# Four reorderings in a four-layer graph-attention kernel: PE fillers, two masks on TensorE, rows by pairs on ScalarE, one exponent earlier

## What was changed

Five things are edited. (1) `WARM 4` and `WARM 2` (products into the free bank 7) are put into two places of the opening, and the fillers at the entries of layers 2 and 3 are changed. (2) Steps 8 and 9 of both GAT layers join `FUSED`. (3) The rows of the second halves of layers 2 and 3 (`ACT_ROWS`) are centred by ScalarE instead of VectorE. (4) For these two halves (`BY_PAIRS`) the statistics, the transposes and the rectifying go two tiles at a time, in layer 2 also the value projection and its gating. (5) In the steps, `Z 10` goes ahead of the first division and `Z 15` ahead of `ELU 0`. The waits on semaphores are counted anew to suit.

```diff
@@ -57,10 +57,11 @@
 DVE_LOW0 = (9, 10, 12, 13, 15)
 DVE_LOW1 = (22, 24, 25, 28, 29, 30, 31)
 AW = 2 * (DH + 1)
-ACT_ROWS = ((2, 0),)
+ACT_ROWS = ((2, 0), (2, 1), (3, 1))
+BY_PAIRS = ((2, 1), (3, 1))
 DVE_MASK = ()
 POOL_TILES = (2,)
-FUSED = (0, 1)
+FUSED = (0, 1, 8, 9)
 Z_PLACES, P_PLACES = 12, 8
 S1_ROW0, S1_ROW1 = DK, 3 * DH
...
@@ -86,8 +87,8 @@
 
     put(("LN", 0, 0), ("LN", 0, 1), ("NR", 0, 0), ("T", 0, 0), ("QK", 0, 0, 0), ("QK", 0, 1, 0))
     put(("NR", 0, 1), ("MASK", 0), ("QL", 0, 0, 0), ("T", 0, 1), ("TURN", 0), ("MASK", 1), *s1(0, 0, 0, 0), ("QK", 0, 1, 1))
-    put(*s1(0, 0, 1, 0), ("TURN", 1), ("MASK", 2), ("MASK", 3), *s1(0, 0, 3, 0), ("TURN", 3), ("SET1",))
-    put(*s1(0, 0, 0, 1), *s1(0, 0, 1, 1), *s1(0, 0, 2, 0), ("TURN", 2), *s1(0, 0, 3, 1), ("V", 0, 0), *s1(0, 0, 2, 1))
+    put(*s1(0, 0, 1, 0), ("TURN", 1), ("MASK", 2), ("MASK", 3), *s1(0, 0, 3, 0), ("WARM", 4, 7), ("TURN", 3), ("SET1",))
+    put(*s1(0, 0, 0, 1), *s1(0, 0, 1, 1), ("WARM", 2, 7), *s1(0, 0, 2, 0), ("TURN", 2), *s1(0, 0, 3, 1), ("V", 0, 0), *s1(0, 0, 2, 1))
     put(("QK", 0, 0, 1), ("QL", 0, 1, 0), ("WARM", 2, 7), ("M", 0, 0), ("VL", 0, 0), ("QL", 0, 1, 1), ("WARM", 3, 7))
     put(("QL", 0, 0, 1))
     put(("MASK", HT))
@@ -171,13 +172,14 @@
     for layer in (2, 3):
         g = [[[("G", layer, hf, t, kh) for t in range(HT)] for kh in range(2)] for hf in range(2)]
         if layer == 2:
-            put(("LN", 2, 1), ("WARM", 12), ("NR", 2, 1), ("T", 2, 1), ("WARM", 3), *g[0][0][2:], g[1][0][0], ("V", 2, 1))
+            put(("LN", 2, 1), ("WARM", 12), ("NR", 2, 1), ("TP", 2, 1, 0), ("TP", 2, 1, 1), ("WARM", 2), *g[0][0][2:], g[1][0][0],
+                ("VP", 1, 0), ("VP", 1, 1))
             put(("SC", 2, 1), ("SA", 2, 0), ("V2", 0), ("LN2", 1), *g[1][0][1:3], ("WARM", 13), ("SV", 2, 1), ("SB", 2, 1))
             put(("WARM", 13), ("N2", 1), *g[0][1], ("V2", 1), ("C", 2, 0), g[1][0][3], ("CM", 2, 0), ("CB", 2, 0))
         else:
             put(("T", 3, 0), ("WARM", 9), ("ELU", 1), ("LN", 3, 1), ("NR", 3, 1), ("SC", 3, 0), ("V", 3, 0), ("SV", 3, 0))
-            put(("T", 3, 1), ("SB", 3, 0), ("VC", 3, 0), *g[0][0][0:3], ("WARM", 2), ("SC", 3, 1), ("SV", 3, 1), ("WARM", 1))
-            put(("SB", 3, 1), ("SA", 3, 0), g[0][0][3], ("V", 3, 1), *g[0][1], ("WARM", 2), ("C", 3, 0), g[1][0][0])
+            put(("TP", 3, 1, 0), ("TP", 3, 1, 1), ("SB", 3, 0), ("VC", 3, 0), *g[0][0][0:3], ("WARM", 6), ("SC", 3, 1), ("SV", 3, 1), ("WARM", 2))
+            put(("SB", 3, 1), ("SA", 3, 0), g[0][0][3], ("V", 3, 1), *g[0][1], ("WARM", 5), ("C", 3, 0), g[1][0][0])
             put(("CM", 3, 0), ("CB", 3, 0), ("VC", 3, 1))
         steps = 2 * T
 
@@ -193,10 +195,10 @@
         ahead[6] = exponent(7) + g[1][1][2:3]
         ahead[7] = g[1][1][3:4] + [("C", layer, 1)]
         ahead[8] = exponent(8) + exponent(9)
-        ahead[10] = [("DIV", layer, 0, 0), *exponent(10), ("DIV", layer, 0, 1), *exponent(11), *exponent(12)]
+        ahead[10] = [*exponent(10), ("DIV", layer, 0, 0), *exponent(11), ("DIV", layer, 0, 1), *exponent(12)]
         ahead[11] = [("POS", 0)] * (layer == 2) + exponent(13)
         ahead[12] = exponent(14)
-        ahead[13] = [("ELU", 0)] * (layer == 2) + exponent(15)
+        ahead[13] = exponent(15) + [("ELU", 0)] * (layer == 2)
         ahead[15] = [("LN", 3, 0), ("NR", 3, 0)] * (layer == 2)
         for s in range(steps + LAG):
             put(*ahead.get(s, ()))
@@ -206,8 +208,8 @@
                 put(("AV", layer, s - LAG))
             if s == 0:
                 put(("CM", layer, 1), ("SA", layer, 1))
-            if s == T:
-                put(("CB", layer, 1))
+            if s == (T if layer == 2 else T + 1):
+                put(("CM", layer, T), ("CB", layer, 1), ("CM", layer, T + 1))
         put(("DIV", layer, 1, 0), ("DIV", layer, 1, 1))
         if layer == 2:
             put(("POS", 1))
...
@@ -568,13 +587,29 @@
                     last = pe.transpose(bk[:, tile_cols(n)], hn[:, hf * HT + n], ident_f[:])
                 last.then_inc(wk_full, 1)
 
+            def transpose_pair(layer, hf, pair):
+                bk = take("TP", layer, hf, pair)
+                for n in range(2):
+                    t = hf * HT + 2 * pair + n
+                    pe.wait_ge(ln_ready, HT * (nth("NR", layer, hf) - 1) + 2 * pair + n + 1)
+                    last = pe.transpose(bk[:, tile_cols(n)], hn[:, t], ident_f[:])
+                last.then_inc(wk_full, 1)
+
+            def project_pair(hf, pair):
+                bk = take("VP", hf, pair)
+                pe.wait_ge(h_ready, turned(2, hf, pair))
+                for n in range(2):
+                    last = pe.matmul(bk[:, tile_cols(n)], h_t[:, tile_cols(hf * HT + 2 * pair + n)], w_sb["v2"][:],
+                                     start=(n == 0), stop=(n == 1), skip_group_check=True)
+                last.then_inc(wk_full, 1)
+
             def project_qk(layer, i, hf):
                 bk = take("QK", layer, i, hf)
...
@@ -748,9 +783,10 @@
             def score_columns(layer, hf):
                 bk = take("SC", layer, hf)
                 pe.wait_ge(folded, 1)
-                pe.wait_ge(h_ready, nth("T", layer, hf))
                 pair = w_s2[:, 4:6] if layer == 2 else w_s3[:]
                 for n in range(HT):
+                    if n % 2 == 0:
+                        pe.wait_ge(h_ready, turned(layer, hf, n // 2 if (layer, hf) in BY_PAIRS else 1))
                     last = pe.matmul(bk[:, 2 * n:2 * n + 2], h_t[:, tile_cols(hf * HT + n)], pair, start=(n == 0),
                                      stop=(n == HT - 1), skip_group_check=True)
                 last.then_inc(wk_full, 1)
...
@@ -887,9 +927,10 @@
 
             def negative_rows(layer, hf):
 
-                act.wait_ge(var_ready, nth("LN", layer, hf))
                 for n in range(HT):
                     t = hf * HT + n
+                    if n % 2 == 0:
+                        act.wait_ge(var_ready, counted(layer, hf, n // 2 if (layer, hf) in BY_PAIRS else 1))
                     act.activation(hn[:, t], x_sb[:, t], ACT.Identity, bias=mean_var[:, hf, n, 0:1], scale=-1.0)\
                         .then_inc(ln_ready, 1)
 
@@ -897,6 +938,11 @@
                 bk = full("T", layer, hf)
                 sign = -1.0 if (layer, hf) in ACT_ROWS else 1.0
                 act.activation(h_t[:, cols_of(hf)], bk, ACT.Relu, scale=sign).then_inc(h_ready, 1)
+
+            def rectify_pair(layer, hf, pair):
+                bk = full("TP", layer, hf, pair)
+                at = hf * HALF + pair * 2 * P
+                act.activation(h_t[:, at:at + 2 * P], bk[:, 0:2 * P], ACT.Relu, scale=-1.0).then_inc(h_ready, 1)
 
             def high_qk(layer, i, hf):
                 bk = full("QK", layer, i, hf)
...
@@ -1049,13 +1097,16 @@
 
             def norm_stats(layer, hf):
                 wait_rows(dve, layer, hf)
-                for n in range(HT):
-                    last = dve.bn_stats(stats[:, hf, n], x_sb[:, hf * HT + n])
-                last.then_inc(stat_s, 1)
-                dve.wait_ge(stat_s, nth("LN", layer, hf))
-                for n in range(HT):
-                    last = dve.bn_aggr(mean_var[:, hf, n], stats[:, hf, n])
-                last.then_inc(var_ready, 1)
+                pairs = 2 if (layer, hf) in BY_PAIRS else 1
+                for pair in range(pairs):
+                    tiles = range(pair * 2, pair * 2 + 2) if pairs == 2 else range(HT)
+                    for n in tiles:
+                        last = dve.bn_stats(stats[:, hf, n], x_sb[:, hf * HT + n])
+                    last.then_inc(stat_s, 1)
+                    dve.wait_ge(stat_s, counted(layer, hf, pair if pairs == 2 else 1))
+                    for n in tiles:
+                        last = dve.bn_aggr(mean_var[:, hf, n], stats[:, hf, n])
+                    last.then_inc(var_ready, 1)
 
             def norm_rows(layer, hf):
                 if (layer, hf) in ACT_ROWS:
...
@@ -1170,6 +1221,18 @@
                 dve.wait_ge(gate_s, hf + 1)
                 for n in range(HT):
                     t = hf * HT + n
+                    last = dve.scalar_tensor_tensor(out=raw[:, t], in0=bk[:, tile_cols(n)], scalar=gate[:, t:t + 1],
+                                                    in1=shifted[:, t], op0=ALU.mult, op1=ALU.add)
+                last.then_inc(raw_ready, 1)
+
+            def gate_pair(hf, pair):
+
+                bk = full("VP", hf, pair)
+                dve.wait_ge(shift_ready, 1)
+                dve.wait_ge(folded, 1)
+                dve.wait_ge(gate_s, hf + 1)
+                for n in range(2):
+                    t = hf * HT + 2 * pair + n
                     last = dve.scalar_tensor_tensor(out=raw[:, t], in0=bk[:, tile_cols(n)], scalar=gate[:, t:t + 1],
                                                     in1=shifted[:, t], op0=ALU.mult, op1=ALU.add)
                 last.then_inc(raw_ready, 1)
```

(33 more changed lines are left out.)

## The program it belongs to

```python
# layer 2 (layer 3 is the same without gates, inner norm, residual and elu)
h = layernorm((x * node_weights + node_bias + x) @ W) * gamma + beta
s1, s2 = h @ a1, h @ a2
e = leaky_relu(s1[:, None] + s2[None, :], 0.2)
att = softmax(where(adj > 0, e, -9e15), axis=-1)
out = elu(att @ h + h)
```

## Where the time went without the edit

| what | us |
|---|---|
| median of three runs | 220.06 |
| the profiled execution's own time | 218.77 |
| its span, first to last instruction, slowest core (core 6) | 217.0 |
| spans of the other cores | 215.6 to 216.6 |
| TensorE busy | 186.9 (86%) |
| VectorE busy | 172.2 (79%) |
| GpSimd busy | 127.2 (59%) |
| ScalarE busy | 104.8 (48%) |

### Profiler output for the unedited kernel

The page is one execution under the profiler, slowest core; times in us unless marked ns, Lnnn a source line. Parts: engine busy times, 40 slices in busy tenths (PEclk is TensorE's granted clock), DMA queues, the critical chain, the costliest instruction groups (busy, mean ns, idle before and its releaser), DMA issues. The chain is left out here.

```text
span 217.0 us, 4945 instructions; the slowest of 8 cores (215.6 to 217.0 us)
## 1 busy us (share of the span) xinstructions
PE 186.9 (86%) x1709; PEld 126.2 (58%) x1731; DVE 172.2 (79%) x511; ACT 104.8 (48%) x161; POOL 127.2 (59%) x119
## 2 busy tenths in 40 slices
PE   6768889989999989888989989799998879787693
PEld 6435557658543436444546666556587766576683
DVE  2769994486699679778887887898998988999842
ACT  2175557433326544544555757221365734555461
POOL 3443465270643977878786599045488962038690
PEclk9999999999999999999999999999999999999999
DMA  4999200000111122100000000000000000000001
GB/s 120 250 328 309 40 0 3 3 2 0 33 44 42 44 52 53 37 0 3 3 2 3 0 3 3 0 0 3 2 0 0 3 0 0 6 0 0 24 27 48
DMA packets 8632, 8.08 MB, mean 37 GB/s; under 512 B 2208, under 2 KB 7584, under 8 KB 8608
## 3 DMA queue, kind: packets, MB, share of 16 engines
q1 hardware_dynamic: 8608, 7.76, 12.8%
HBM read 5.65 MB, written 0.52 MB: 28 GB/s over the span
## 5 line engine op out<-in xcount | busy, mean ns | idle before, releaser
L1431 POOL TENSOR_TENSOR p_lo<-p 128x1024 f16<-128x1024 f32 (+1 forms) x36 | 59.6, 1664 | 30.3 <-ACT p L938 30.1
L938 ACT ACTIVATE p<-bank 128x1024 f32<-128x1024 f32 (+1 forms) x48 | 42.2, 882 | 35.1 <-PE bank L663 22.4
L1469 POOL TENSOR_TENSOR p<-p,mask_t 128x512 f32<-128x512 f32 x28 | 32.3, 1180 | 15.7 <-DVE p L1310 15.3
L816 PE MATMUL bank<-v,adj_sb 128*128 128x129 f32 x256 | 35.5, 285 | 5.4 <-ACT adj_sb L968 4.7
L816 PEld LDWEIGHTS bank<-v,adj_sb 128*128 128x128 f32 x256 | 30.9, 191 | 9.8 <-issue 5.5
L1191 DVE CUSTOM_DVE_ANT_0 junk<-bank,mask_a 128x512 bf16<-128x512 f32 x40 | 26.4, 688 | 9.5 <-PE bank L619 8.8
L968 ACT ACTIVATE adj_sb<-p,s_col 128x512 f32<-128x512 f32 x32 | 23.1, 721 | 21.3 <-POOL p L1469 16.3
L1191 DVE CUSTOM_DVE_ANT_0 junk<-bank,mask_a,mx_half 128x512 bf16<-128x512 f32 x40 | 28.6, 748 | 3.4 <-PE bank L619 2.0
L1310 DVE SCALAR_TENSOR_TENSOR p<-adj_sb,s_fall,bank 128x512 f32<-128x512 f32 x28 | 19.8, 742 | 1.1 <-PE bank L799 1.1
L708 PEld LDWEIGHTS bank<-v,p 128*128 128x128 bf16 x256 | 16.4, 97 | 7.1 <-issue 4.8
L708 PE MATMUL bank<-v,p 128*128 128x66 f16 x256 | 18.4, 191 | 2.3 <-DVE p_lo L1197 0.7
(11 more groups left out here) (156 smaller groups left out, 366.7 us busy)
## 6 DMA issues: line engine op xcount, KB each, us to landing
adj_sb<-in_adj SPq DMA_DIRECT2D x8, 512.0 KB, 10.9
x_sb<-in_x SPq DMA_DIRECT2D x2, 256.0 KB, 4.0
st_k<-high SPq DMA_DIRECT2D x16, 32.0 KB, 1.8
st_q<-high SPq DMA_DIRECT2D x16, 32.0 KB, 1.9
out<-x_sb SPq DMA_DIRECT2D x4, 128.0 KB, 1.8
w_v<-in_v SPq DMA_DIRECT2D x4, 64.0 KB, 6.8
st_k<-low SPq DMA_DIRECT2D x8, 32.0 KB, 1.9
st_q<-low SPq DMA_DIRECT2D x8, 32.0 KB, 1.9
```

The source lines that it names most:

```text
L816: last = pe.matmul(bank[:, bk, col:col + VW], p_gat[:, gat_step(layer, s) % P_PLACES, tile_cols(n)], values[:, kt], start=first, stop=(kt ...
L938: act.activation(p32[:, at, 0:width], flat, ACT.Exp, scale=scale).then_inc(exp_done, 1)
L1431: pool.tensor_tensor(p_lo[:, at, cols], p32[:, at, cols], p_hi[:, at, cols], ALU.subtract)\
L1469: pool.tensor_tensor(at, at, mask_t[:, kt, cols_of(hf)], ALU.add).then_inc(zm_pool, 1)
```

## Timing with the edit

New time over old: 0.9859, so faster.

The changed kernel takes 217.09 us (median of four runs) against 219.63 us for the kernel before beside it; the ratio is 0.9859, with a 95% interval of 0.9823 to 0.9896. That is faster by 1.0 to 1.8%. The fourth run of the changed kernel took 220.58 us, with two cores at a mean granted clock of 0.990 and 0.989; it is a slow run and counts in the median, not in the ratio. The profiled execution took 216.91 us (218.77 before) and its slowest core spans 215.1 us (217.0 before).

What follows compares the result with a forecast made beforehand. The kernel was taken to pass from layer to layer, so each entry and tail counts in full; five places (0, -1.0, -0.6, -0.2, -0.6) sum to -2.4 us of 220.06, giving 217.7 us, range 216.2 to 219.6.

Steps and rivals of the forecast that it cites:

- The opening: Kernel's start: four filling products fit into TensorE's 1.70 us wait for a mask and move nothing: 0.
- layer 2's last steps: Layer 2's tail: last exponent ahead of ELU and two masks fewer let VectorE itself set the end: -0.6 us.
- layer 3's last steps: Layer 3's tail: two GpSimd masks fewer (-2.26 us), partly lost to a later first mask and starving: -0.6 us.
- the way to a slower kernel: TensorE's order: mask products and longer fillers delay work VectorE awaits, 0.5 to 0.8 us each; ends near 220.6 us.
- Layer 2's entry: Start of layer 2: centring by pairs on ScalarE lets the gating follow about 1.0 us earlier: -1.0 us.
- Layer 3's entry: Start of layer 3: VectorE drops 0.88 us, but the scores' broadcast waits behind transposes for ScalarE's slower rows: -0.2 us.

## Looking back

### Why the prediction was right in its total and wrong in most of its terms

The total was right: 217.7 us was forecast and 217.09 measured, a fall of 2.4 us against one of 2.54. Five places were costed, and only one was sized well. The opening and layer 2's last steps gave 1.9 to 2.2 us more than forecast, the two entries and layer 3's last steps 1.6 us less. That the total came out all the same is luck.

**The opening, forecast 0, was -1.2 to -1.5 us: the step that failed outright.** I argued that four filling products inside TensorE's 1.70 us wait for a mask move nothing, since the granted clock of the one profiled execution was full in every slice (the other two products of the opening I did not cost). They move no work, but with them TensorE's clock falls to half on fewer cores. The kernel before, with the fillers alone, took 219.01 us against 220.19; the change without the opening's six products took 218.59 us against 217.09 with them, and 17 of its 72 cores had a mean granted clock below 0.995 against none of 24 (20 of 80 against 2 of 32 with each kernel's slowest launch). In 18 launches of the kernel before, 50 of 144 cores had a mean granted clock of 0.984 or 0.992 and spanned 217.9 us against 216.0 for the others, and the slowest of eight cores sets the time. That those cores fell in the opening is inferred: no kept trace of the kernel before shows a fall, but the two traced falls of the change without the six products lie there, at 16 to 22 us. The profiled launch of before, at 218.77 us, had no such core; the three timed ones took 219.21 to 220.63 us, and that distance was the sign to read.

**Layer 2's last steps, forecast -0.6 us, were -1.32: the right place and too small a term.** I counted only the 0.68 us that VectorE idled because the last exponent went behind the ELU. That wait did shrink, but to 0.35 us and not to nothing, so VectorE did not set the end as I had said. And VectorE's two updates of x also shrank, from 1.21 to 0.68 and from 2.47 to 1.82 us. The second shrinks with the order alone (1.82 us with the masks back on GpSimd too); the first needs the pauses that two masks fewer leave on GpSimd (1.15 us with the masks back). With GpSimd idle, behind these steps, the same two updates take 0.69 and 0.76 us. On the other side, the first exponent of these steps waits 0.78 instead of 0.56 us for TensorE. Why the order alone takes the second update from 2.47 to 1.82 us was not taken apart: GpSimd masks beside it in both. This is the main part of the gain that every core shows, and it hangs on the order first: with the old order put back and all else kept, the kernel took 219.89 us, a ratio of 0.999 to the kernel before. With the masks of steps 8 and 9 put back on GpSimd and the new order kept, it took 217.89 us. The masks on TensorE under the old order even lose 0.71 us in layer 2, because they stand ahead of the weighing that the first division, and behind it GpSimd, waits for. This is the way to a slower kernel that I had named (mask products ahead of the seventh and eighth weighings), and the new order is what closes it.

**Layer 2's entry, forecast -1.0 us, was -0.13.** With the mean subtracted on ScalarE, the gating was to follow 1.0 us earlier, and it did follow about 1.1 us earlier. What I left out is what it then met: an addition of VectorE with both operands in SBUF came to lie beside GpSimd's scaling of the values and took 0.90 us, ending 0.02 us after it. So the step that failed here is that the whole 1.0 us would reach the end of the stage. With that scaling moved behind the root of the statistics the addition took 0.17 us and the stage was 0.74 us shorter.

**Layer 3's entry, forecast -0.2 us, was +0.35.** The broadcast of the scores was to come a little earlier, with VectorE's 0.88 us of centring gone but ScalarE slower at it, and it did come 0.25 us earlier. Then VectorE waited 0.52 us for the second score columns. 0.24 us of the loss comes with the longer fillers (the kernel before with the fillers alone shows it), and with pairs the same place waits for a bank that ScalarE empties late: with the filler cut from six products to two, TensorE waits 0.95 us for it and VectorE still 0.52. That the bank is the cause is read from the releaser in the trace and from the order in which banks are handed out; a kernel with another bank for it was not tried.

**Layer 3's last steps, forecast -0.6 us, were -0.43**, for the reason given: GpSimd masks six tiles instead of eight, but starts 1.4 us later in the stage (1.3 forecast) and pauses 0.23 and 0.21 us (0.4 forecast).

So two causes make the measured gain of 2.5 us, and the entries take 0.2 back: VectorE's order in steps 8 to 15, with the two masks on TensorE, gives 1.75 us on every core (1.32 in layer 2), and six filling products in the opening take 1.2 to 1.5 us off the slowest core. These terms add up to 2.7 to 3.0 us; they come from different sets of launches and are no closer than that. The rows centred by pairs on ScalarE give next to nothing: without them the kernel took 217.59 us, and by stages they are worth -0.13 and +0.11 us.

The Trainium skill, "SBUF — State Buffer", section "Who interferes with whom", says that a VectorE instruction with two SBUF inputs contends with a GpSimd instruction that reads SBUF, that the ports they share are an exclusive lock, and that the order of issue decides who blocks. The trace agrees: the addition, which came second, ended with GpSimd's operation (147.60 and 147.58 us), and took 0.17 us without it.

### What to carry to other kernels

Compare every core's clock and span over several launches before calling a filler useless: one profiled execution with a full clock says little about the slowest of eight cores. Where two engines take turns at one memory path, an earlier operation is worth nothing until you know beside what it will run; look up the other engine's timeline at the new time, and put first in the order what feeds the engine that paces the loop. Splitting an item into two also takes one more bank of a rotation, so look at which release every later item then waits for.

### What the runs showed of the hardware

- The granted clock has two levels in these traces, full (2.4 GHz) and half (1.2 GHz). It fell after short waits of TensorE: 1.19 and 0.58 us close together in the opening (core 6 without the fillers), 1.96 us in layer 3's steps (seven of eight cores with the masks put back), 0.95 us at layer 3's entry with the short filler (one core of eight). It did not fall after 1.70 and 0.58 us in the opening on core 0 of the same launch without the fillers, nor on core 6 of the kernel before: the same code with the same waits fell on some cores and not on others. On the core 6 that fell the clock was 0.89, 0.50 and 0.76 in the stretches from 16 to 22 us, with TensorE busy without a gap from 18 us on, and full after that. The Trainium skill, "TensorE: Matmul & The Clock Gate", Part 1, states that half rate is the default and that activity releases it; the stretches at 0.50 after a wait agree.
- A fall cost its core 1.9 us of span in the kernel before (217.9 against 216.0), 2.2 in the change without the opening's fillers, only 0.14 to 0.31 us in layer 3's last steps (12.21 to 12.38 against 12.07), where GpSimd sets the pace, and nothing in layer 2's last steps under the old order (14.68 against 14.69).
- An addition of 128x8 elements took 0.17 us alone and 0.90 us behind a GpSimd operation of 1.26 us; an update of x of 128x512 took 0.68 us in a pause of GpSimd and 1.21 us beside its masks.
